# Expert weights loaded by expert in pieces of 4 KB per partition, and the sixth modulation sum moved to the head of chunk 2

### What does this kernel compute?

```python
mod = (silu(c) @ wmod).reshape(8, 6, 1, 1024)          # sa, ca, ga, sb, cb, gb
ga, gb = (sign(g) * maximum(abs(g), 0.25) for g in (ga, gb))
h = layernorm(x) * (1 + ca) + sa
x = x + ga * attention(h)                              # causal, latent k and v of 32, 8 heads
h = layernorm(x) * (1 + cb) + sb
shared = (silu(h @ w_sg) * (h @ w_su)) @ w_sd
routed = sum over the top 2 of 8 experts of p_e * (silu(h @ w_gate[e]) * (h @ w_up[e])) @ w_down[e]
x = x + gb * (shared + routed)
```

### Which lines change?

The 192 KB of weights are laid out by expert: eight slots of 24 KB per partition, each of six regions of 4 KB (two of gate, two of up, two of down). One load fills a region; for gate and up partition p takes rows 8p to 8p+7, of which a region holds four, so the source is 8 KB in one piece per partition, and for down it is two pieces of 4 KB. Since the row order of gate and up changes, the second norm writes h2 with its columns permuted, and the router's transpose reads it straight. The arrays of the earlier stages keep their order, now in regions 0 to 23 (LOW, experts 8, 0, 1, 2) and 24 to 47 (UPP, experts 3 to 6). TensorE's address of a routed tile's weights is the slot plus 512 elements times k % 4. The sixth sum over wmod (sums[5], rows[5]) stands with low loads in the first 12 units of chunk 2, ahead of the turn and projections of chunk 3, and the eight low regions that wait for it follow there instead of in chunk 3. Four row loads (ldx 14 and 15, ly 0 and 1) are issued earlier.

```diff
+SLOT_ELEMS = 3 * D * HE // 128
+def held(region):
+    s = region // 6
+    return (E if s == 0 else s - 1), region % 6
...
-    f = weave(prep_turn(3) + prep_project(3), sums[5] + rows[5])
-    f = with_weights(f, loads((12, 13, 14, 15), LOW) + loads((20, 21), LOW))
+    head = with_weights(sums[5] + rows[5], loads((12, 13, 14, 15), LOW) + loads((20, 21), LOW)) + loads(range(8), LOW)
+    f = prep_turn(3) + prep_project(3)
     f += [("ldx", 0), ("ldx", 1)] + with_weights(post_run(range(0, 3)), loads((22, 23), LOW) + loads((6, 14), UPP))
-    s += merge(attention(2), f)
-    f = with_weights(post_run(range(3, 12)), loads(range(8), LOW) + loads((0,), UPP))
+    s += merge_early(attention(2), head, 12, f)
+    f = loads((0,), UPP) + post_run(range(3, 12)) + [("ldx", 14), ("ldx", 15), ("ly", 0), ("ly", 1)]
...
         if t >= 8:
-            s += late[:7]
-            del late[:7]
+            s += late[:2]
+            del late[:2]
...
-    last = [("w", 7, k) for k in range(24)]
+    last = [("w7", q) for q in range(6)]
...
+        w_q = [at("w_q%d" % q, [128, 7 * SLOT_ELEMS + 4 * HE], BF16, 4096 * q) for q in range(6)]
+        def w_of(k, e):
+            o = SLOT_ELEMS * phys(e) + HE * (k % 4)
+            return w_q[k // 4][:, o:o + HE]
...
+                def fetch(region, e, q):
+                    if q < 4:
+                        side, src = q // 2, (dwsg, dwsu)[q // 2] if e == E else (dwgate, dwup)[q // 2][e]
+                        rows = src.rearrange("(p k) n -> p k n", k=8)[:, 4 * (q % 2):4 * (q % 2) + 4, :]
+                        dst = w_region(region).rearrange("p (k n) -> p k n", k=4)
+                    else:
+                        side = 2
+                        rows = dwdown[e].rearrange("(c p) n -> p c n", p=128)[:, 2 * (q % 2):2 * (q % 2) + 2, :]
+                        dst = w_region(region).rearrange("p (c n) -> p c n", c=2)
+                    done = d_ws if e == E else d_w7 if e == 7 else d_wm[side]
+                    gpsimd.dma_start(out=dst, in_=rows).then_inc(done, 16)
...
-                        gpsimd.wait_ge(p_proj, 24)
+                        gpsimd.wait_ge(v_macc, 48)
...
-                                         h2o[:, i % 2, :].rearrange("p (a k) -> p k a", k=8)[:, dc, :], identb[:])
+                                         h2o[:, i % 2, 128 * dc:128 * (dc + 1)], identb[:])
...
-                    byte = pe.to_reg(place * 2 + (base + 8192 * k))
-                    m = pe.matmul(dst, lhsT, w_k[k][:].rearrange("p a b -> p (a b)")[:, bass.ds(place, 512)],
+                    o = place + HE * (k % 4) if k % 4 else place
+                    byte = pe.to_reg(o * 2 + (base + 4096 * (k // 4)))
+                    m = pe.matmul(dst, lhsT, w_q[k // 4][:, bass.ds(o, HE)],
                                   start=start, stop=stop)
...
-                    vec.scalar_tensor_tensor(h2o[:, i % 2, :], lnt[:], st_mv[:, i, 1:2], sab[:], ALU.mult,
+                    vec.scalar_tensor_tensor(h2o[:, i % 2, :].rearrange("p (k a) -> p k a", k=8),
+                                             lnt[:].rearrange("p (a k) -> p k a", k=8), st_mv[:, i, 1:2],
+                                             sab[:].rearrange("p (a k) -> p k a", k=8), ALU.mult,
                                              ALU.add).then_inc(v_h2, 1)
```

More of the change, by code:

```diff
@@ L77, in post @@
 def post(i):
-    ahead = [("ldx", i + 2)] if i + 2 < NT else []
+    ahead = [("ldx", i + 2)] if i + 2 < 14 else []
     return [ahead + [("out", i, 0), ("out", i, 1)], [("stat", i)], [("n", i)], [("xr", i)], [("rt", i)]]
@@ L119, in with_weights, with loads @@
     return spread(s, w) if w else s
-def loads(pages, experts):
-    return [("w", e, k) for k in pages for e in experts if not (e == E and k >= 16)]
+LOW, UPP = 0, 24
+def loads(pages, half):
+    return [("w", half + k) for k in pages if held(half + k) not in ((E, 4), (E, 5))]
 def attention(c):
@@ L199, in routed_tile @@
     return s
-LOW = (8, 0, 1, 2)
-UPP = (3, 4, 5, 6)
 def schedule():
@@ L243, in schedule @@
     s += [("pv", NU - 2), ("pv", NU - 1), ("nz", 3, 3), ("tail", 0)]
-    s += [("lh", 0), ("lh", 1), ("lh", 2), ("ly", 0), ("ly", 1), ("ly", 2)]
+    s += [("lh", 0), ("lh", 1), ("lh", 2), ("ly", 2)]
     rest = {n: [] for n in range(-1, NT)}
@@ L266, in schedule @@
         if t >= 8:
-            s += late[:7]
-            del late[:7]
+            s += late[:2]
+            del late[:2]
     s += [("gat", NT), ("gat", NT + 1), ("xt", NT), ("gat", NT + 2)]
-    last = [("w", 7, k) for k in range(24)]
+    last = [("w7", q) for q in range(6)]
     for t in range(NT, NT + NR):
         s += routed_tile(t)
-        if t > NT:
-            s += last[:2]
-            del last[:2]
+        if (t - NT) % 2:
+            s += last[:1]
+            del last[:1]
     s += [("at", NT + NR - 1), ("dn", NT + NR - 1)]
@@ L352, in at, with w_region @@
             return nc.alloc_sbuf_tensor_at(name, shape, dt, offset=base + off)
-        w_k = [at("w_%d" % k, [128, 8, 512], BF16, 8192 * k) for k in range(24)]
+        w_q = [at("w_q%d" % q, [128, 7 * SLOT_ELEMS + 4 * HE], BF16, 4096 * q) for q in range(6)]
+        def w_of(k, e):
+            o = SLOT_ELEMS * phys(e) + HE * (k % 4)
+            return w_q[k // 4][:, o:o + HE]
+        def w_region(r):
+            o = SLOT_ELEMS * (r // 6)
+            return w_q[r % 6][:, o:o + 4 * HE]
         def low(name, shape, dt, page, off=0):
-            return at(name, shape, dt, 8192 * page + off)
+            return at(name, shape, dt, 4096 * (LOW + page) + off)
         def high(name, shape, dt, page, off=0):
[L362 to L369, removed]
+            return at(name, shape, dt, 4096 * (UPP + page) + off)
+        wm = low("wm", [128, 8, D], F32, 0)
+        xr = low("xr", [128, NXR, D], F32, 8)
+        hT = low("hT", [128, 8, 2 * D], BF16, 16)
+        q_aug = high("q_aug", [128, 2, 2 * D], BF16, 0)
         k_aug = high("k_aug", [128, T], BF16, 2)
@@ L391, in build_program @@
         wo_pk = high("wo_pk", [128, 2, D], BF16, 10)
-        wq_in = high("wq_in", [128, 4, 4 * D], BF16, 11)
+        wq_in = high("wq_in", [128, 4, 2 * D], BF16, 11)
         q2 = high("q2", [128, 4, 512], BF16, 11)
@@ L399, in build_program @@
         wku_s = high("wku_s", [32, 2, 128], F32, 15)
-        wo_in = high("wo_in", [128, 4, 4 * D], BF16, 18)
+        wo_in = high("wo_in", [128, 4, 2 * D], BF16, 18)
         xw = [high("xw%d" % k, [128, D], F32, 18 + k) for k in range(NX)]
@@ L669, in normalise1, with weights_last, weights @@
                                          ALU.mult, ALU.add).then_inc(g_n1, 1)
-                def weights(e, k):
-                    if e in (8, 0, 1, 2):
+                def fetch(region, e, q):
[9 more added lines that the diff above has]
+                    gpsimd.dma_start(out=dst, in_=rows).then_inc(done, 16)
+                def weights_last(q):
+                    gpsimd.wait_ge(p_dn, 2 * NT)
+                    fetch(q, 7, q)
+                def weights(region):
+                    k = region % 24
+                    if region < UPP:
                         if k < 8:
@@ L679, in weights @@
                             gpsimd.wait_ge(p_proj, 6 * ((k - 16) // 2 + 1))
-                    elif e == 7:
-                        gpsimd.wait_ge(p_dn, 2 * NT)
                     elif k == 0:
@@ L713, in weights @@
                         gpsimd.wait_ge(v_ln, NT)
[L714 to L726, removed]
+                    fetch(region, *held(region))
                 def scale_wsd(n):
                     if n == 0:
-                        gpsimd.wait_ge(p_proj, 24)
+                        gpsimd.wait_ge(v_macc, 48)
                         gpsimd.wait_ge(v_row, 8)
@@ L734, in scale_wsd @@
                     cols = slice(512 * (n % 2), 512 * (n % 2 + 1))
-                    gpsimd.tensor_tensor(w_k[16 + n][:, phys(E), :], wsd_in[n % 2][:], gbv[:, cols],
+                    gpsimd.tensor_tensor(w_of(16 + n, E), wsd_in[n % 2][:], gbv[:, cols],
                                          ALU.mult).then_inc(g_wsd, 1)
@@ L776, in _ @@
                     if kind == "w":
-                        weights(n, item[2])
+                        weights(n)
+                    elif kind == "w7":
+                        weights_last(n)
                     elif kind == "lwo":
@@ L1043, in expert_mm @@
                     if t < NT:
-                        return pe.matmul(dst, lhsT, w_k[k][:, phys(E), :], start=start, stop=stop)
+                        return pe.matmul(dst, lhsT, w_of(k, E), start=start, stop=stop)
                     place = w_place[t % 2]
-                    byte = pe.to_reg(place * 2 + (base + 8192 * k))
-                    m = pe.matmul(dst, lhsT, w_k[k][:].rearrange("p a b -> p (a b)")[:, bass.ds(place, 512)],
+                    o = place + HE * (k % 4) if k % 4 else place
+                    byte = pe.to_reg(o * 2 + (base + 4096 * (k // 4)))
```

(26 more changed lines are left out.)

### What does the profiler show before the change?

One profiled execution on the slowest core, in us unless ns is written; L12 is line 12 of the kernel. 1 busy time (PEld: TensorE's weight loads), 2 busy tenths in 40 slices (PEclk: granted clock), 3 DMA queues, 4 the chain that ended last, 5 costly groups with the idle time before them and its releaser, 6 DMA issues.

```text
span 794.4 us, 14563 instructions; the slowest of 8 cores (784.2 to 794.4 us)
## 1 busy us (share of the span) xinstructions
PE 600.9 (76%) x4007; PEld 281.4 (35%) x4067; DVE 386.0 (49%) x590; ACT 320.9 (40%) x424; POOL 345.3 (43%) x404
## 2 busy tenths in 40 slices
PE   0428676788887778866975888659997999999891
PEld 0425322232232223222443444325443444545440
DVE  4455395765346677771686642213332333333331
ACT  0252444655776477763322322213332333333230
POOL 3000555192001234442014780206777766667654
PEclk9967687895899698895999799969999999999996
DMA  9999689999903989999579999957999988888877
GB/s 210 241 327 305 97 182 223 203 195 261 185 1 58 213 192 232 227 257 208 189 221 174 212 219 226 209 153 131 144 156 145 146 130 127 131 132 133 118 107 92
DMA packets 72617, 141.25 MB, mean 178 GB/s; under 512 B 9408, under 2 KB 36512, under 8 KB 72544
## 3 DMA queue, kind: packets, MB, share of 16 engines
q0 software_dynamic: 47040, 62.43, 56.0%
q1 hardware_dynamic: 24192, 77.61, 30.8%
q10 hardware_dynamic: 1312, 0.28, 0.2%
HBM read 130.57 MB, written 41.42 MB: 216 GB/s over the span
## 4 chain that ended last, share of the span: by engine, by line
DMA 32%; PE 29%; issue 15%; DVE 11%; ACT 6%; POOL 3%; SPq 2%; ACTq 1%; DVEq 0%; POOLq 0%
DMA y<-yb,idx_s 19%; DMA wm<-wmod 5%; PE sp L942 4%; PE ps L963 4%; PE ps L899 4%; PE sp L1044 4%; DMA xg<-h_rows,idx_g 3%; PE sp L1047 2%; ACT pT L1619 2%; DMA xg<-h_rows 2%; PE ps L1044 2%; DVE acc L1187 2%; POOL y L770 2%; SPq L548 1%; DMA h_rows<-h_rows 1%
## 5 line engine op out<-in xcount | busy, mean ns | idle before, releaser
L1619 ACT ACTIVATE pT<-sp 128x1024 bf16<-128x1024 f32 (+3 forms) x160 | 139.6, 895 | 85.3 <-PE sp L946 40.9
L770 POOL DMA_INDIRECT y<-yb,idx_s x78 | 123.2, 1579 | 66.9 <-DMA y<-yb,idx_s 41.7
L1047 PE MATMUL sp<-w,xT 128*128 x611 | 148.9, 383 | 2.6 <-ACT xT L1646 1.5
L1475 DVE SCALAR_TENSOR_TENSOR yb<-ps,w_slot,gbv 128x512 f32<-128x512 f32 x78 | 58.6, 751 | 91.2 <-DMA y<-yb,idx_s 61.0
L1646 ACT COPY xT<-ps 128x1024 bf16<-128x1024 bf16 x55 | 55.7, 1013 | 115.4 <-PE ps L1037 104.1
L1457 DVE TENSOR_TENSOR act_s<-sp,silu_s 128x512 bf16<-128x512 f32 x55 | 38.0, 691 | 122.5 <-PE sp L1047 77.8
L1660 ACT ACTIVATE silu_s<-sp 128x512 bf16<-128x512 f32 x55 | 32.8, 597 | 147.7 <-PE sp L1047 95.7
L1047 PEld LDWEIGHTS sp<-w,xT 128*128 128x128 bf16 x624 | 59.7, 98 | 68.7 <-issue 15.4
L942 PE MATMUL sp<-q_aug,k_aug 64*128 64x512 bf16 (+3 forms) x320 | 66.2, 408 | 11.8 <-ACT pT L1619 10.5
L1047 PE MATMUL ps<-w,actT 128*128 x300 | 71.3, 379 | 3.3 <-DVE yb L1475 1.6
L963 PE MATMUL ps<-pT,va 128*32 128x512 bf16 (+3 forms) x320 | 66.3, 412 | 0.0
(11 more groups left out here) (207 smaller groups left out, 870.9 us busy)
## 6 DMA issues: line engine op xcount, KB each, us to landing
wm<-wmod SPq DMA_DIRECT2D x48, 512.0 KB, 10.8
xr<-x SPq DMA_DIRECT2D x16, 512.0 KB, 19.5
w<-w_up POOLq DMA_DIRECT2D x64, 128.0 KB, 9.7
w<-w_down POOLq DMA_DIRECT2D x64, 128.0 KB
xw<-x SPq DMA_DIRECT2D x16, 512.0 KB, 9.9
y<-xw SPq DMA_DIRECT2D x16, 512.0 KB, 8.6
w<-w_gate POOLq DMA_DIRECT2D x64, 128.0 KB
yb<-y SPq DMA_DIRECT2D x10, 512.0 KB, 7.1
```

The costliest lines, as they stand in the source:

```text
L770: gpsimd.indirect_dma_start(dy_half[:, :], bass.IndirectOffsetOnAxis(ap=idx_s[:, dch, r:r + 1], axis=0), yb[:, t % 2, cols], None, compute ...
L1047: m = pe.matmul(dst, lhsT, w_k[k][:].rearrange("p a b -> p (a b)")[:, bass.ds(place, 512)], start=start, stop=stop)
L1475: vec.scalar_tensor_tensor(yb[:, t % 2, cols], ps[6 + dch][:, :], w_slot[:, r:r + 1], gbv[:, cols], ALU.mult, ALU.mult).then_inc(v_y, 1)
L1619: act.activation(pT[:, u % 4, :, 0:w], sp[u % 2][:, :, 0:w], ACT.Exp).then_inc(a_exp, 1)
```

### How fast was the old version?

| | us |
|---|---|
| median of 3 runs | 796.04 (794.86 to 806.14) |
| profiled execution | 796.0 |
| its span, slowest core | 794.4 |
| spans of the 8 cores | 784.2 to 794.4 |
| TensorE busy | 600.9 |
| VectorE busy | 386.0 |
| GpSimd busy | 345.3 |
| ScalarE busy | 320.9 |

### What was expected?

The prediction saw late row loads and gathers behind full DMA engines as the limit in the shared and routed stages. About 14 us there plus 3 us of TensorE time, 17 off 796, gave 779 us, range 763 to 799.

### Faster or slower?

Run time went up by 2.6%.

The changed kernel took 821.35 us (median of 4 runs, 813.44 to 833.41) beside 795.45 us of the kernel before (4 runs, 791.71 to 806.14). The ratio is 1.0261, with a 95% interval of 1.0208 to 1.0314: slower by about 21 us. (The ratio leaves disturbed runs out, the medians do not, so they differ.) The profiled execution took 815.49 us; its slowest core spans 813.9 us, the eight cores 799.4 to 813.9 us.

The account below looks back on a forecast made before the run.

Parts of the forecast that it names:

- only change places: 0: Chunks 2 and 3: the sixth sums, 8 of 1.3 us, and the turn of chunk 3 were priced at 0.
- half empty by its DMA share of 0.45: Chunk 2: the eight low regions move to where the DMA engines stand at 0.45; no separate gain in us was given.
- The 14 us in the shared stage: Shared stage's end and first gather: half of the 11.17 and 17.50 us waits comes back, about 14 us.
- The 3 us in the routed stage: Routed stage: about half the gap between TensorE's 76.72 and 70.33 us of 80 comes back, 3 us.
- GpSimd was freed as forecast: From 560 us: 18 fewer loads of the last expert free about 11 us of GpSimd, which ends the scatters' chain.
- The rival that was feared, a slower TensorE by further register instructions: Behind the first gather: varying weight offsets lengthen three of four routed matmuls by a tenth, some 20 us; time near 805 us.

### Why was the prediction wrong?

The forecast was 779 us, faster by 17 us, from 14 us less waiting in the shared stage, 3 us in the routed stage, and nothing for moving the sixth sum. Measured was a ratio of 1.0261, some 21 us slower. The main cause is that TensorE stood 9.7 us on average at the head of chunk 2 for the sixth sum, and the attention behind it in its list stood too.

**The step that failed: that the sixth sum and the turn of chunk 3 "only change places: 0".** With only the sum and the low loads moved, and the weights still in 128 KB loads, the kernel took 1.0181 times the time before (1.0096 to 1.0266), about 14 of the 21 us; 10.0 us of them existed when the shared stage began. The sum was priced by its VectorE time, 8 steps of 1.3 us, which indeed stays. Its neighbours were not looked at. Before, the eight steps stood between transposes and projections, so TensorE had work whenever VectorE summed. At the head of chunk 2 they stand alone, and two fp32 matmuls that need the finished sum close the group; all later scores stand behind them in TensorE's list. TensorE stood 8.5 to 10.7 us there, on each of the eight cores, for none before.

The larger part of the wait is VectorE's own time. With only the place changed VectorE waited for no transfer, and still TensorE stood 7.5 to 7.8 us while the eight steps ran. With the change but without the sixth transfer of wmod TensorE waited 5.1 us, for 9.7 with it, and the shared stage began 5.2 us earlier. This transfer part comes from the pieces beside it: the last transfer of wmod, issued at 189.3 us, landed at 211.8 us in the changed kernel and at 201.4 us with the place alone, and VectorE waited 5.0 and 0.0 us for wmod there. The forecast had also taken the stretch from 200 to 240 us for half empty by its DMA share of 0.45, but that mean was made of 1.06 from 205 to 215 us and 0.01 from 220 us on. What the wait costs was tried by moving the two matmuls, with the eight VectorE operations that use their results, behind the projections: the first transpose of the shared stage came at a mean of 380.8 us in place of 388.1. With the pieces and the sum in its old place it came at 375.9. So 7.3 of these 12.2 us go with the wait and those eight operations. For the remaining 4.9 us the cause stays open: the projections of chunk 3 crowded into fewer units, the low loads beside them and a lower granted clock are all in that stretch.

A part of the price is the clock. TensorE's granted clock was 0.50 while it stood (it had fallen just before), and the pairs of score matmuls right behind the wait took 0.61 us, for 0.39 at the higher level. No run separates this from the wait itself.

The Trainium skill (PSUM — Partial Sum Buffer, Engine vs sequencer instructions) says that the queues of ScalarE, VectorE and GpSimd are strict FIFO and that TensorE's matmuls start in program order. The trace agrees: in the 10.7 us of core 5 no score ran, and ScalarE, which waits for scores, was busy for 1.02 us of the 10 from 210 to 220 us.

**Not seen: the price of the new row order.** The diff shows the second norm's last operation reading lnt and sab with a step of eight elements; the forecast has no term for it. It took 2.10 us in place of 1.28, for 16 tiles. With the row order alone changed the kernel took 1.0077 times the time before (1.0049 to 1.0105), about 6 us, and the shared stage began 6.4 us late. VectorE is 13.55 us of 20 busy from 340 to 360 us in the kernel before and 16.53 with the pieces and the new row order, in the chunk where its results release TensorE. With the row order alone TensorE's waits for one of these results, the tiles that the second norm starts from, grew from 8.3 to 12.4 us. The Trainium skill (SBUF — State Buffer, Door 1: The DMA port swizzle) says that SBUF is read in lines of 16 bytes and that a step up to 4 fp32 elements is free while a larger one pays. In lnt the step is 8 fp32 elements, 32 bytes, and the trace agrees with 2.10 for 1.28 us.

The two ratios, 1.0181 and 1.0077, together give 1.026, and 1.0261 was measured: the pieces themselves then come out at about nothing, within the 0.01 or so that the intervals leave. The parts do not simply add, as the pieces make the wait for the sum longer in the new place only. Two runs that differ in the pieces (and the four row loads issued earlier), both with the new row order and the old place, show why: with the pieces the shared stage takes 149.4 us for 156.1, and the routed stage 270.0 us for 265.4.

**The 14 us in the shared stage: right in kind, three times too large.** The stretch from its first transpose to the first routed matmul went from 154.9 to 150.1 us. TensorE's wait for rows gathered by index did fall from 26.7 to 11.3 us, but its wait for the plain row loads rose from 6.2 to 12.4 us, and the chain after still has row loads of 11.63 and 16.47 us in it, where the forecast took back half of 11.17 and 17.50. Its chain of waits (start, us, what):

```profile
384.56 8.74 DMA xg<-h_rows
...
486.12 11.63 DMA h_rows<-h_rows
...
503.79 16.47 DMA xg<-h_rows
```

The row loads beside the long weight loads take as long as they did. A transfer's length in the chain is not what TensorE loses by it: TensorE waited 3.7 us for the 11.63, and before the change 3.4 us for the 11.17 and 11.7 us for the 17.50.

**The 3 us in the routed stage: did not come, it took 3.3 us more.** GpSimd was freed as forecast: from 540 to 640 us it is busy for 54.88 us in place of 75.71, as it issues fewer loads. But it had not been the limit. With the pieces in place and the sum in its old one it waits longer for the scatters that it had itself issued, which follow one another: kernel before, then the pieces with the old place, 540 to 640 us.

```profile
POOL y L770 <- DMA y<-yb,idx_s: 10.7, 7, 2.6
```

```profile
POOL y L791 <- DMA y<-yb,idx_s: 27.6, 14, 3.8
```

**The rival that was feared, a slower TensorE by further register instructions, came in small.** A routed matmul's median is 379 ns in both kernels, and from 640 to 720 us TensorE works 77.55 us of 80, for 76.72 before. But before some of these matmuls TensorE now sits idle with nothing that it waits for in the profile. Before (523 to 794 us, core 4) and after (535 to 814 us, core 5; us, times, longest):

```profile
PE sp L1047 <- issue: 0.2, 1, 0.2
```

```profile
PE sp L1071 <- issue: 4.5, 12, 0.9
```

Over the eight cores this is 0.2 us before and 3.7 us after. It is 3.4 to 3.8 us in all five runs with the new layout and 0.2 to 0.8 us in the three with the old one, so it goes with the layout, and it is as large as the 3.3 us lost. The diff makes three more weight addresses for each routed tile; that these instructions are the cause fits, but no run tried it.

**What was right.** The DMA share of 200 to 240 us rose from 0.45 to 0.87 and the GpSimd queue's share fell from 56.0 to 49.5%; neither made the kernel faster.

### What carries over to other kernels?

When engines walk fixed lists, a moved operation is priced by who stands behind it in every engine's list and by what ran beside it, not by its own duration: a group of one engine's work needs filler for the others, and the instruction that consumes its result belongs as late as its reader allows. When a layout is changed to please the DMA, the operation that pays for it (here a step of eight elements on VectorE) has to be in the sum, tile by tile. Engine time saved on a queue or on GpSimd is a gain only where the chain shows no second link, here the scatters, that takes its place. A mean DMA share over a long stretch can hide a full part and an empty one; split it before something is moved there.

### What did the runs show of the hardware?

- An fp32 scalar_tensor_tensor of 128x1024 from SBUF to bf16 takes 1.28 us with contiguous reads and 2.10 us with both tensors read at a step of 8 elements (32 bytes in the fp32 one, 16 bytes in the bf16 one) and a contiguous write. Which of the two reads costs was not measured.
- A transpose whose 128x128 bf16 operand lies with a step loads it in 146 to 148 ns, a contiguous one in 98 ns; the transposes' own medians were 225 to 226 ns and 219 ns.
- GpSimd's time for a load grows little with its size: median 554 to 593 ns for 128 KB with one piece of 2 KB per partition, 571 to 578 ns for 512 KB with one piece of 8 KB, 728 ns with two pieces of 4 KB, 774 to 782 ns with four of 2 KB.
- The same bytes in 26,624 packets for 47,040 cut the queue's share of the engines' span from 56.0% of 794.4 us to 49.5% of 813.9 us only, that is from 445 to 403 us of all 16 engines: 43% fewer packets, 9% less time. With the same 26,624 packets and the sixth sum in its old place it was 52.1% of 799.1 us, 416 us.
- While TensorE stood for the sixth sum its granted clock was 0.50 (1.2 GHz) on all eight cores from 205 to 215 us, for 0.74 to 1.00 in the kernel before.
- The last 512 KB transfer of wmod took 12.3 us from issue to landing beside weight loads of 128 KB, 13.5 us beside loads of 512 KB in pieces of 2 KB, and 22.5 us beside loads of 512 KB in pieces of 8 KB (means over the cores). With the place alone changed it took 12.6 us; with the 8 KB pieces it took 22.2 us when the spreading matmuls stood behind the projections and 22.6 us when the sum was in its old place. With the 128 KB loads in the new row order it took 15.8 us.
